# Six z tiles of image 0 moved from the last stage of a two-layer kernel to the end of its scan

**Trace summary.** How to read it: one execution, slowest core, us unless ns; L and a number is a source line. 1 busy time by engine, 2 the same in 40 slices (tenths; PEclk the granted TensorE clock), 3 DMA queues, 4 the chain that set the end, 5 groups by cost and what they waited for, 6 DMA issues and landing times.

```text
span 624.8 us, 5048 instructions
## 1 busy us (share of the span) xinstructions
PE 530.1 (85%) x1452; PEld 263.0 (42%) x1452; DVE 521.5 (83%) x527; ACT 339.7 (54%) x509; POOL 156.3 (25%) x126
## 2 busy tenths in 40 slices
PE   7999999567479974628997998899999889778995
PEld 6444444133247751303442443344444544546542
DVE  2999999799787769995657999899899999999443
ACT  3446544467866617675869745734571843732440
POOL 5000000102576702035606220000620033215200
PEclk7999999756575555658999997999999899998999
DMA  9200000000000000007000000000000000010102
GB/s 245 68 1 0 1 1 0 0 0 2 1 1 0 0 4 0 0 8 195 0 1 0 1 0 1 0 1 0 2 0 0 1 1 0 1 50 11 40 16 86
DMA packets 3748, 11.50 MB, mean 18 GB/s; under 512 B 412, under 2 KB 808, under 8 KB 3720
## 3 DMA queue, kind: packets, MB, share of 16 engines
q1 hardware_dynamic: 2960, 9.87, 5.9%
q10 hardware_dynamic: 760, 1.30, 0.8%
HBM read 8.02 MB, written 3.15 MB: 18 GB/s over the span
## 4 chain that ended last, share of the span: by engine, by line
PE 25%; DVE 23%; issue 4%; ACT 2%; DVEq 0%; ACTq 0%
DVE y L1780 11%; PE t_out_ps L1515 8%; PE t_ring L1506 6%; PE t_conv_ps L1575 2%; DVE t_ema_h L1786 2%; PE t_conv_ps L1478 2%; DVE t_ema_w L1786 2%; PE t_ring L1564 2%; PE t_conv_ps L1615 1%; DVE y L1748 1%; DVE y L1756 1%; DVE y L1764 1%; PE t_mean_ps L1484 1%; DVE u L1861 1%; PE t_conv_ps L1536 1%
## 5 line engine op out<-in xcount | busy, mean ns | idle before, releaser
L1780 DVE SCALAR_TENSOR_TENSOR y<-t_pad,inner_params,y 128x1024 f32<-128x1024 f32 x64 | 92.6, 1452 | 1.6
L280 DVE SCALAR_TENSOR_TENSOR u<-c_pad,inner_params,u 128x1024 f32<-128x1024 f32 x64 | 82.2, 1284 | 2.2
L1515 PE MATMUL t_out_ps<-y,inner_params 128*96 128x512 f32 x180 | 80.0, 594 | 2.9 <-DVE y L1764 1.8
L1575 PE MATMUL t_conv_ps<-t_pad,t_diag 128*128 128x512 f32 x144 | 62.6, 592 | 0.0
L1133 POOL TENSOR_TENSOR t_sum_y<-y 128x512 f32<-128x512 f32 x12 | 21.3, 1774 | 164.4 <-DVE y L1844 141.3
L197 PE MATMUL banks<-c_ten_pad,c_diag 128*128 128x512 f32 x128 | 55.9, 593 | 0.0
L1506 PE MATMUL t_ring<-xz,model_params 96*128 96x512 f32 x96 | 47.0, 634 | 4.4 <-ACT t_gate L1261 4.4
L1515 PEld LDWEIGHTS t_out_ps<-y,inner_params 128*96 128x96 f32 x180 | 28.9, 163 | 48.7 <-issue 46.2
L1564 PE MATMUL t_ring<-t_xn,model_params 96*128 96x512 f32 x96 | 43.6, 598 | 2.1 <-ACT t_pad L1271 2.0
L575 POOL TENSOR_TENSOR ssm_drive<-ssm_drive,ssm_dtu 128x528 f32<-128x528 f32 (+1 forms) x15 | 38.4, 2563 | 25.8 <-DVE ssm_drive L938 25.8
L186 PE MATMUL banks<-xn,model_params 96*128 96x512 f32 x96 | 43.2, 607 | 0.0
(11 more groups left out here) (193 smaller groups left out, 1036.2 us busy)
## 6 DMA issues: line engine op xcount, KB each, us to landing
u<-in_x SPq DMA_DIRECT2D x4, 768.0 KB, 10.1
xn<-in_x SPq DMA_DIRECT2D x3, 768.0 KB, 15.4
out<-u SPq DMA_DIRECT2D x3, 768.0 KB, 4.3
inner_params<-in_inner_params SPq DMA_DIRECT2D x1, 769.0 KB, 9.1
out<-u SPq DMA_DIRECT2D x2, 384.0 KB, 3.0
model_params<-in_model_params ACTq DMA_DIRECT2D x2, 288.0 KB, 8.4
xn<-in_x ACTq DMA_DIRECT2D x1, 384.0 KB, 5.6
xn<-in_x SPq DMA_DIRECT2D x1, 384.0 KB, 4.9
```

The costliest lines, as they stand in the source:

```text
L280: dve.scalar_tensor_tensor(out, window, t.conv_w0[:, c, k:k + 1], out, ALU.mult, ALU.add).then_inc(taps_done[c], 1)
L1515: last = pe.matmul(place[:, m, :], w[:, k, m * MP:(m + 1) * MP], part(b, half, k), start=(k == 0), stop=(k == CT - 1))
L1575: last = pe.matmul(conv_ps[:, half, :, :], diag[:, k, :], pad[TEN][:, half * ROWS + di:(half + 1) * ROWS + di, dj:dj + WW], start=(k == 0) ...
L1780: dve.scalar_tensor_tensor(here, window, t.conv_w1[:, c, k:k + 1], here, ALU.mult, ALU.add).then_inc(taps_done[c], 1)
```

**Timings so far.**

| What | Value |
| --- | --- |
| median of 3 runs | 627.09 us (626.51 to 627.61) |
| the profiled execution | 626.66 us, span 624.8 us |
| busy share of the span | PE 85%, DVE 83%, ACT 54%, POOL 25% |
| chain that ended last | PE 25%, DVE 23%, issue 4%, ACT 2% |
| TensorE records per call, z tiles of image 0 | 4 + 8 + 8 + 4 |
| granted TensorE clock, 270 to 280 us | 0.50, PE busy 0.79 us |
| granted clock, 280 to 285 us | 0.50, PE busy 5.00 us |
| granted clock, 285 to 290 us | 0.98, PE busy 2.93 us |
| granted clock, 290 to 345 us | 1.00 throughout |

**Task.**

```python
xz = gn(x) @ W_in                              # 192 -> 768
x_val, z = xz[..., :384], xz[..., 384:]
xv = silu(depthwise_conv3x3(x_val) + conv_b)
y = y1 + y2 + y3 + y4                          # four scans over xv
y = layernorm(y) * gamma + beta
x = x + (y * silu(z)) @ W_out                  # layer 0
# layer 1
local = depthwise_conv3x3(gn(x) @ W_in + b_in)
mixed = 0.25 * (lr + rl + tb + bt) + local     # moving averages along w and h
x = x + layernorm(mixed) @ W_out + b_out
```

**Patch.** TensorE multiplies all six z tiles of image 0 at the end of its program in the scan's block, behind the loop over rows, into six of the eight PSUM banks. ScalarE reads them with its six silus first in the last stage, and four loads of its function tables are left out there. The PSUM tensor `banks` stays open through the last stage, whose own PSUM tensors become views of it; `mean(1)` uses a ring bank. The z calls of image 0 leave TensorE's list; the other calls keep their order.

```diff
+EARLY = ((0, 1, 2), (3, 4, 7))
...
+                    eng.reg_alu(done, done, 1, ALU.add)
             eng.nop()
+            return eng.snap(done)
...
-            rows(pe, head, rest)
+            total, rests = rows(pe, head, rest), pe.snap(rests_added)
+            pe.wait_ge(pre_copied, CT * total + CT)
+            pe.wait_ge(xd_copied, 2 * total + 2)
+            pe.wait_ge(weighed[0], CT * total)
+            pe.wait_ge(rest_added, rests)
+            for half in range(2):
+                for c in range(CT):
+                    for k in range(MT):
+                        pe.matmul(t.banks[:, EARLY[half][c], :], t.w_in0[:, k, DI + c * P:DI + (c + 1) * P],
+                                  t.xz[:, k, half * NX:(half + 1) * NX], start=(k == 0), stop=(k == MT - 1))
...
+                    if j == 0:
+                        act.activation(gate[:, half, c, :], t.banks[:, EARLY[half][c], :], ACT.Silu).then_inc(early_read, 1)
+                        continue
...
             load_tables(SILU)
+            silu_z(0, 0, 0, 1, 2)
+            silu_z(0, 1, 0, 1, 2)
             squares(0)
             squares(1)
-            silu_z(0, 0, 0)
             squares(2)
             load_tables(EXP_AND_LN)
             reciprocal_std(0)
             reciprocal_std(1)
-            load_tables(SILU)
-            silu_z(0, 0, 1, 2)
             scale_output_weights()
             squares(3)
-            silu_z(0, 1, 0, 1)
-            load_tables(EXP_AND_LN)
             reciprocal_std(2)
-            load_tables(SILU)
-            silu_z(0, 1, 2)
             normalise_for_z(1)
-            load_tables(EXP_AND_LN)
             reciprocal_std(3)
...
             mean(2)
-            z(0, 0, 0)
             variance(0)
             variance(1)
             mean(3)
-            z(0, 0, 1, 2)
             shift_of_beta()
-            z(0, 1, 0, 1)
             variance(2)
-            z(0, 1, 2)
             project_gate(0, 0)
             variance(3)
```

More of the change, by code:

```diff
@@ L805, in rest @@
                 add_up(last_job)
+                pe.reg_alu(rests_added, rests_added, NDIR, ALU.add)
+            rests_added = pe.alloc_register("rests_added")
+            pe.reg_mov(rests_added, 1)
             pe.sem_inc(xdbl_ready, 1)
@@ L1019, in gate_mix_and_project @@
     MIX_X = (1 + GAIN / 2) / (GAIN / 4 * (1 - DECAY ** 2))
[L1020 to L1023, removed]
+    RING = ("z100 z101 z102 z110 z111 z112 l000 l001 l020 l021 l010 l011 z200 z201 z202 z210 z211 z212 z300 z301 z302 "
+            "z310 l100 l101 l120 l121 z311 z312 l110 l111 l200 l201 l220 l221 l210 l211 p2200 p2201 p2210 p2211 l300 l301 "
+            "l320 l321 p2000 l310 l311 p2001 p2010 p2011 p3200 p3201 p3210 p3211 p3000 p3001 p3010 p3011 p3100 p3101 "
+            "p3110 p3111").split()
     PASSES = "s0 q0 s1 q1 s2 q2 s3 q3".split()
@@ L1032, in gate_mix_and_project @@
         sb = lambda what, shape: ctx.enter_context(nc.sbuf_tensor(f"t_{what}", shape, F32))
-        psum = lambda what, shape: ctx.enter_context(nc.psum_tensor(f"t_{what}", shape, F32))
         whole_u = u[:, :, :, :, :].rearrange("p b k h w -> p (b k h w)")
@@ L1050, in gate_mix_and_project @@
             sb(what, [MP, MT]) for what in ("group_neg", "group_ln", "group_rstd", "offset", "shift"))
-        mean_ps, var_ps = psum("mean_ps", [P, NX]), psum("var_ps", [P, NX])
-        out_banks = psum("out_ps", [P, MT, NX])
+        mean_ps, var_ps, out_banks, ring = t.banks[:, 0, :], t.banks[:, 1, :], t.banks[:, 2:4, :], t.banks[:, 4:6, :]
         out_ps = out_banks[0:MP, :, :]
-        ring = psum("ring", [P, 2, NX])
-        conv_ps = psum("conv_ps", [P, 2, ROWS, WW])
+        conv_ps = t.banks[:, 6:8, :].rearrange("p a (h w) -> p a h w", w=WW)
         group_ps = conv_ps[0:MP, 0, 0, 0:MT]
@@ L1064, in gate_mix_and_project @@
             sem("scaled"), sem("gated"), sem("projected"), sem("weighed"), sem("out_read"))
+        early_read = sem("early_read")
         xz_ready, xn_ready, ring_ready, ring_read = sem("xz_ready"), sem("xn_ready"), sem("ring_ready"), sem("ring_read")
@@ L1070, in gate_mix_and_project @@
         conv_ready, conv_read, turned_ready = sem("conv_ready"), sem("conv_read"), [sem(f"turned_ready{c}") for c in VEC]
-        ema_steps = [[sem(f"ema_{axis}_steps{i}") for i in range(LAST)] for axis in "wh"]
+        ema_steps = [[sem(f"ema_{axis}_steps{i}") for i in range(NB)] for axis in "wh"]
         mixed_rows, mixed_columns = sem("mixed_rows"), [sem(f"mixed_columns{k}") for k in range(CT)]
@@ L1098, in mean_place @@
         def mean_place(n):
-            return conv_bank[n % 2] if at_end(n) else mean_ps[:, :]
+            return ring[:, 1, :] if n == 1 else conv_bank[n % 2] if at_end(n) else mean_ps
         def var_place(n):
-            return ring[:, n % 2, :] if n >= END else out_banks[:, n, :] if n < 2 else var_ps[:, :]
+            return ring[:, n % 2, :] if n >= END else out_banks[:, n, :] if n < 2 else var_ps
         def rstd_place(n):
@@ L1239, in normalise_for_z @@
                 act.wait_ge(sems.x_again[j], 16)
-                act.wait_ge(ring_ready, z_at(j - 1, 1, CT - 1) + 1)
+                if j > 1:
+                    act.wait_ge(ring_ready, z_at(j - 1, 1, CT - 1) + 1)
                 for k in range(MT):
@@ L1481, in mean @@
                     pe.wait_ge(centred, CT * n)
+                    if n == 2:
+                        pe.wait_ge(early_read, 1)
                     if n == 4:
@@ L1490, in variance @@
                         pe.wait_ge(ring_read, len(RING))
+                    if n < 2:
+                        pe.wait_ge(early_read, n + 3)
                     for k in range(CT):
@@ L1495, in variance @@
                     pe.wait_ge(sum_square_done, 2 * (n - 2) + 2)
+                    if n == 2:
+                        pe.wait_ge(early_read, 2)
                     after(pe, log_done, n if n > 2 else 0)
@@ L1503, in z @@
                     item = z_at(j, half, c)
+                    if item == 0:
+                        pe.wait_ge(early_read, 2 * CT - 1)
+                    elif item == 1:
+                        pe.wait_ge(centred, 2 * CT)
                     after(pe, ring_read, item - 1)
@@ L1761, in apply_gate @@
                     here = line(j, half, k)
-                    dve.wait_ge(ring_read, z_at(j, half, k) + 1)
+                    if j == 0:
+                        dve.wait_ge(early_read, CT * half + k + 1)
+                    else:
+                        dve.wait_ge(ring_read, z_at(j, half, k) + 1)
                     dve.wait_ge(scaled, CT * n + k + 1)
@@ L1811, in ema_forward @@
                         dve.wait_ge(taps_done[c], len(TAPS) * (i + 1))
[L1812 to L1815, removed]
+                    earlier = max((b for b in range(i) if c in ON_DVE[b]), default=None)
+                    if earlier is not None and axis:
+                        dve.wait_ge(mixed_columns[c], earlier + 1)
+                    elif earlier is not None:
+                        dve.wait_ge(mixed_rows, mixed_before(earlier) + ON_DVE[earlier].index(c) + 1)
                     source = turned[:, c, :, :] if axis else y[:, i, c, :, :]
@@ L2019, in stages @@
         selective_scans(nc, t, sems, u, y)
-    gate_mix_and_project(nc, t, sems, d, out, y, u)
+        gate_mix_and_project(nc, t, sems, d, out, y, u)
 _SOURCES = {"conv_w0": "L0_conv_conv_w", "conv_w1": "L1_conv_conv_w", "w_x": "L0_conv_W_x", "a_log": "L0_conv_A_log",
```

**Estimate beforehand.** The prediction took TensorE to head the chain of waits almost alone from 279 to 328 us. A 1.1 us later first projection plus two low-clock spells of 3.2 us gave 7.5 us, hence 634.5 us, range 627.0 to 638.5.

**Outcome.** The edit cost 1.1% of the run time.

The changed kernel takes 632.88 us against 626.51 us (five runs of each), a ratio of 1.0108 with a 95% interval of 1.0078 to 1.0138: slower. A second measurement of the same kernel, beside the experiments, gave 634.06 us against 626.04 us, ratio 1.0098 (1.0062 to 1.0134).

The account below looks back on a forecast made before the run.

Parts of the forecast that it names:

- VectorE's setup: Start of the last stage: 5.6 us of setup before the first centring, hidden until now, ends the second centring near 294.9 instead of 289.5 us.
- Start and length of z ahead of the border: End of the scan: z starts near 272 us, partly at half clock, ends near 285.4; last stage 6.3 us later on every engine.
- Two slow spells, 3.2 us each: Last stage: low TensorE clock after new waits for the second centring (4.3 us) and gate (6 us), about 3.2 us each.
- the sum: Predicted loss: 1.1 us from the first projection ending at 315.2 instead of 314.1, plus 3.2 and 3.2 for low clock: 7.5 us.
- Carried to the end: From 354 us on: VectorE's long work hangs on the delayed chain and carries its delay to the kernel's end.
- The four table loads saved on ScalarE: Last stage: the four saved loads free ScalarE, which isn't last there; no size given.

**Why the prediction was right.**

The prediction was slower, 634.5 us; measured were 632.9 us and, in a second measurement, 634.1 us. **The main cause:** z was not taken off the path. It was put ahead of a border that all engines wait at, and pushed it back by 6.8 us, counted from the last flags of the scan. The stretch behind the border, up to the end of the first projection, then took 35.9 us instead of 34.9, although TensorE had 10.3 us less to do in it. When the things named below were removed together (VectorE's setup moved to a later wait, the pool's sum held back behind the gate, three waits of TensorE filled with spare matmuls), the border still came 6.8 us late, but that stretch fell to 28.5 us and the kernel took 626.06 us against 626.25.

- **Start and length of z ahead of the border.** Predicted was a start near 272 us, once VectorE's flags let TensorE out of the scan, a half-clock run-up, an end at 285.4 us and a stage 6.3 us late. Measured were a start at 270.9 to 272.2 us, 1.1 us behind the flags, 13.4 to 13.6 us of z and a stage start 5.4 to 6.8 us late. That spread comes from the scan, whose flags came at 269.8 to 271.1 us; from the flags to the stage it was 8.0 us before and 14.8 to 15.0 us in every trace with all of z. With half of z left out the stage started 6.0 us sooner and the first projection ended 8.3 us sooner (2.0 of them because its gate took 2.07 us), so the late start is passed on in full that far. The median fell by 2.7 us only.
- **VectorE's setup.** Predicted was that, with the means now at full clock, 5.6 us of setup for the moving averages hold up the first centring. It started 5.6 us into the stage. With the setup moved away the third mean started 1.9 us sooner after the stage's start, and the clock stayed up behind it.
- **Two slow spells, 3.2 us each.** The spells came behind waits of 3.94 and 5.84 us (predicted 4.3 and 6), but cost 1.6 and 2.5 us. With spare matmuls in the waits the means and variances were that much shorter, and the projection took 5.39 instead of 7.88 us. This term was oversized by 2.3 us: the high clock came back about 3 and 5 us into the spells, but about 7 us into the slow stretch of the kernel before (eight z records in 7.01 us) that it was sized from.
- **What the sum lacked: the pool (GpSimd).** The gate, VectorE's product of y and silu(z), took 4.09 us instead of 2.07. With VectorE's start and the pool's sum of squares now falling together, three gate instructions ran against it; held back until the gate was done, the sum left it at 2.06 us, and the first projection ended 33.2 us after the stage's start instead of 35.9. These 2.0 us nearly made up for the oversized spells, so the end of the first projection came out where it was predicted (321.6 us by the sum, 320.5 and 321.9 measured). That it came so close is luck: two errors cancelled.
  The Trainium skill says in "SBUF — State Buffer", section "Who interferes with whom", that a VectorE instruction with two SBUF inputs contends with a GpSimd instruction that reads SBUF, and not with one that only writes. The trace agrees: the gate, which reads two SBUF tiles, went from 2.07 to 4.09 us beside a sum of two SBUF tiles, while the six scalings before, which also read two, took 0.74 us each, those beside the pool's memsets like those behind them.
- **What the sum lacked further on.** In five traces with the change whose third wait was left open, the third gate's projection took 6.9 to 7.1 us behind a wait of 1.8 us; in the one trace of before it took 5.39 us behind the same wait. With that wait filled it took 5.39 us. Why the clock stayed up in the trace of before stays open.
- **Carried to the end.** Predicted was that VectorE's long work from 354 us on hands the delay through. It did: in the second measurement the chain was 8.1 us late at 348 us and the span 8.7 us longer. The four table loads saved on ScalarE brought nothing that showed; no run tests them alone.

One edit alone moved the total little: with two waits filled the kernel took 632.21 us, with the setup moved 633.52, with the pool's sum held back and the third wait filled 630.70, against 632.7 for the changed kernel. In part the others took the gain: with the clock kept up 4.1 us were won and 1.7 lost again, most of it to a gate of 5.10 us against the pool; with the setup moved, 3.5 us were won and 0.9 lost behind it. But in the traces the stretch from the stage's start to the end of the third projection did get shorter: 63.5 us in both traces of the changed kernel, 60.9, 60.7 and 59.1 us with the single edits, 54.4 with all (before: 60.8). What is not settled is why the medians follow this so little, and the spread: seven executions of the changed kernel reach from 630.5 to 635.4 us, and with half of z the others were 2 to 6 us longer than the one that was traced. Not tested is what the same remedies would bring the kernel of before.

**What to carry to other kernels.**

Work that is moved into idle time ahead of a border on which all engines wait is free only as far as it ends before the slowest engine gets there; ask when it can start (here a late flag) and at which clock. Then look at what the freed engine will wait for: the next limits were a setup that had hidden behind slow means, two engines on one memory, and the clock after the new waits. Together with the waits that stayed they ate all of the 10.3 us, and it took all the remedies at once to come back to the old time.

**What the runs showed of the hardware.**

Of TensorE's clock: a wait of 1.82 us was followed by a granted clock near 0.50 in five traces and by 1.00 in one, and waits of 2.01 to 2.07 us were followed by 1.00 in several places and by 0.50 in two (one in the first trace of the changed kernel, one with half of z). So the length of a wait alone does not tell what the clock does next. How long it stays low differs too: the projections behind waits of 5.84 and 7.50 us took 7.88 and 7.13 us, the one behind 1.83 us 7.09 us.

Of VectorE and the pool: the three instructions of the gate took 4.09, 5.09 or 5.10 us, depending on where the pool's sums fell, and 2.06 or 2.07 us where the pool's sum came late in them or behind them.
